# Expanding gated rows over all 128 rows of TensorE's array instead of 32

### What does this kernel compute?

```
py = off[:, :, 0] + (ky + row - 1);   px = off[:, :, 1] + (kx + column - 1)
corners = [(y0, x0, (1-wy)*(1-wx)), (y0, x0+1, (1-wy)*wx), (y0+1, x0, wy*(1-wx)), (y0+1, x0+1, wy*wx)]
val = sum over corners of  gather(x, clip(yy)*W + clip(xx)) * (weight * valid)
y = einsum('bckhw,ock->bohw', val * 2*sigmoid(mod), reg_w)
```

### Which lines change?

Every expansion uses all 128 rows of the array. The moving operand is the whole of `gated_rows` and no longer the lane's 32 partitions; the stationary operand is a slice of a larger `row_of`, which has one [128, 128] matrix for every lane and block, with zeros in the rows of the three other lanes. The products with the other lanes' rows are products with zeros, so the result is the same. Number and order of the instructions on every engine are unchanged; the two matmuls of an expansion, which read two different groups of 32 rows before, now both read all rows. The load of `row_of` grows from 128 x 1024 to 128 x 4096 floats, from 512 KB to 2 MB.

```diff
-        minus_place = sb("minus_place", [P, 1]); row_of = sb("row_of", [P, BLOCKS, P])
+        minus_place = sb("minus_place", [P, 1]); row_of = sb("row_of", [P, 2 * DENSE, BLOCKS, P])
...
                 for h in range(2):
-                    lane = slice((2 * a + h) * LANE, (2 * a + h + 1) * LANE)
-                    last = nc.tensor.matmul(area[n % 2][:, h], row_of[lane, j], gated_rows[lane], start=True, stop=True)
+                    last = nc.tensor.matmul(area[n % 2][:, h], row_of[:, 2 * a + h, j], gated_rows[:], start=True, stop=True)
                 last.then_inc(rows_spread, 1)
...
-    a["row_of"] = ((p % W)[:, None, None] == row.reshape(1, 8, P)).astype(np.float32)
+    mine = (p // W)[:, None, None, None] == np.arange(2 * DENSE)[None, :, None, None]
+    a["row_of"] = (mine & ((p % W)[:, None, None, None] == row.reshape(1, 1, 8, P))).astype(np.float32)
```

### What does the profiler show before the change?

The page is one execution under the profiler, slowest core; times in us unless marked ns, Lnnn a source line. Parts: engine busy times, 40 slices in busy tenths (PEclk is TensorE's granted clock), DMA queues, the critical chain, the costliest instruction groups (busy, mean ns, idle before and its releaser), DMA issues. The chain is left out here.

```text
span 3083.3 us, 39789 instructions
## 1 busy us (share of the span) xinstructions
PE 2497.4 (81%) x15188; PEld 1140.1 (37%) x15188; DVE 2077.0 (67%) x2023; ACT 956.8 (31%) x1238; POOL 1378.6 (45%) x1094
## 2 busy tenths in 40 slices
PE   3656659888898889888898889863799898998898
PEld 3544522222222222222222222252455555555555
DVE  4223147555865567555865567778899999999995
ACT  2111150222112211222112211165455455454551
POOL 2000017756544565446545564214454554544542
PEclk8787765666566656666566656577899999999999
DMA  9999945543344434443344434123132222322311
GB/s 366 418 429 429 396 132 149 150 121 109 105 114 114 118 97 116 114 114 111 105 112 116 118 98 113 60 104 103 36 81 55 85 65 58 87 63 68 82 52 55
DMA packets 273068, 417.51 MB, mean 135 GB/s; under 512 B 148292, under 2 KB 223044, under 8 KB 257008
## 3 DMA queue, kind: packets, MB, share of 16 engines
q1 hardware_dynamic: 225072, 281.13, 26.6%
q0 software_dynamic: 47936, 135.56, 15.7%
HBM read 348.18 MB, written 68.33 MB: 135 GB/s over the span
## 5 line engine op out<-in xcount | busy, mean ns | idle before, releaser
L448 POOL DMA_INDIRECT gath<-table,idx x896 | 878.2, 980 | 683.2 <-DVE idx L614 351.9
L768 PE MATMUL p_y<-share,zt 128*64 128x512 f32 x1024 | 500.8, 1085 | 38.4 <-DVE share L651 38.2
L651 DVE TENSOR_TENSOR share<-p_wide,colhat 128x1024 f32<-128x1024 f32 x128 | 156.4, 1222 | 445.7 <-PE p_wide L759 445.6
L668 DVE TENSOR_TENSOR gath<-gath,p_stat 128x1792 f32<-128x1792 f32 x128 | 257.5, 2012 | 27.7 <-DMA gath<-table,idx 27.7
L759 PE MATMUL p_wide<-gated_rows,row_of 32*128 32x512 f32 x512 | 250.7, 1074 | 19.8 <-ACT colhat L525 19.8
L1400 PE MATMUL p_state<-xt,tri_early 128*128 128x512 f32 x512 | 235.3, 602 | 28.7 <-DVE prod L1283 28.7
L759 PE MATMUL p_conv<-gated_rows,row_of 32*128 32x512 f32 x512 | 254.2, 1088 | 0.0
L291 PE MATMUL acc<-ring,win_a 128*32 128x128 f32 x3072 | 137.8, 348 | 141.8 <-DMA ring<-in_w 123.3
L516 ACT ACTIVATE rowhat<-p_wide,minus_place 128x512 f32<-128x512 f32 x16 | 11.0, 688 | 722.4 <-PE p_wide L731 673.6
L768 PEld LDWEIGHTS p_y<-share,zt 128*64 128x64 f32 x1024 | 77.8, 205 | 415.1 <-issue 269.4
L1166 POOL TENSOR_TENSOR gated<-gated,outw_early 128x512 f32<-128x512 f32 x64 | 134.8, 2107 | 212.9 <-ACT gated L1228 212.9
(11 more groups left out here) (264 smaller groups left out, 3923.2 us busy)
## 6 DMA issues: line engine op xcount, KB each, us to landing
ring<-in_w SPq DMA_DIRECT2D x64, 2304.0 KB, 19.4
hidw<-in_hidw SPq DMA_DIRECT2D x34, 1024.0 KB, 5.0
table<-zt SPq DMA_DIRECT2D x256, 112.0 KB
table<-zt SPq DMA_DIRECT2D x512, 56.0 KB
value<-in_inb_value POOLq DMA_DIRECT2D x16, 1024.0 KB, 7.9
gath<-table,idx POOLq DMA_INDIRECT x896, 2.7
xt<-in_x SPq DMA_DIRECT2D x4, 1024.0 KB, 7.8
resid<-xt SPq DMA_DIRECT2D x32, 128.0 KB, 2.3
```

Of the source, the lines that this page charges most:

```text
L448: nc.gpsimd.indirect_dma_start(out=gath[:, t % SLOTS, k].rearrange("p n c -> p (n c)"), out_offset=None, in_=tables[u], in_offset=bass.Ind ...
L651: tt(share[n % GS][:], area[n % 2][:], colhat[a][:], ALU.mult).then_inc(share_ready, 1)
L668: tt(g, g, w, ALU.mult).then_inc(weighted, 1)
L768: last = nc.tensor.matmul(p_y[h * C:(h + 1) * C], zt[u][:, j // 2, FETCHED + a, j % 2], share[n % GS][:, h], start=(n == 0), stop=False)
```

### How long did it take before?

| | |
|---|---|
| median of 3 runs | 3084.33 us (3082.59 to 3085.57) |
| the profiled execution's own time | 3085.18 us |
| its span | 3083.3 us |
| busy in the span: PE, DVE, POOL, ACT | 2497.4, 2077.0, 1378.6, 956.8 us |
| mean granted clock of TensorE | 0.761 |
| layer 1, steady images (574 to 1862 us) | PE 1108.95 us of 1288 busy, clock 0.62 |
| layer 3 (2218 to 3084 us) | PE 770.74 us of 866 busy, clock 1.00 |

### What was predicted before the run?

TensorE at half clock was taken as the bound, VectorE 7 us behind. Gains of 6.0 us in each of 14 images (85), 8.5 in the last and 0.7 in the first sum to 94: 2990 us, range 2960 to 3033.

### What happened to the run time?

Faster: a run takes 3.5% less time than it did.

The changed kernel takes 2975.25 us, the median of four runs (2973.46 to 2978.07), against 3084.95 for the kernel before on the same chip: a ratio of 0.9645, 95% interval 0.9629 to 0.9662. It is 110 us faster; the prediction said 94 (2990 us, range 2960 to 3033). The profiled execution has a span of 2974.5 us, 108.8 less than the 3083.3 before.

What follows compares the result with a forecast made beforehand.

Steps and rivals of the forecast that it cites:

- The bound: In layer 1's products, TensorE at 1.2 GHz sets the pace at 3.92 us a product, with VectorE 7 us behind.
- Two matmuls at once: Expansion halves ran side by side in 2.01 us; afterwards they cannot, costing 4.0 us at 1.2 GHz.
- The clock: In the products, filling the whole array, even with zeros, raises TensorE from 1.2 to 2.4 GHz.
- A product on TensorE: An expansion at 1.9 us plus two gathers at 0.96 makes 2.86 us, where it was 3.92.
- The products: From expand 0 to `spread_rows` in each image: 56.6 us against 63.05, built on VectorE as the next bound.
- First share: Start of an image's products: VectorE's first share comes 2.0 us after expand 0, 1.26 before.
- VectorE's own work: VectorE's work from first to last share of an image's products, without its waits: 52.6 us.
- the loss behind `place`: TensorE idles during VectorE's index computation and its clock falls; 1.0 us charged, between nothing and 3 us.
- The head: Between an image's products and the next: length kept at 35.95 us, with 0.4 us charged for clock shifts.
- Last and first image: Last image gains 8.5 us as VectorE's waits go; the first nets 0.7 us after the larger load.
- The 3 us charged for the constant's load: At the start of layer 1, TensorE waits for 1.5 MB more of `row_of`: 3 us charged to the first image.
- First rival: In every product the clock stays at 1.2 GHz: 5.9 us instead of 3.92, 3550 us total; 7 in 100.

Runs made afterwards that it cites:

- the run with one tap: Changed kernel with products 0 to 7 on all 128 rows and products 8 to 15 back on the 32-row lanes; 3013.96 us.
- 32 rows with filling: 32-row expansions plus unused full-array matmuls: changed kernel, behind expansions and in the pause, 2957.66 us; kernel before, also in the head, 2887.63 us.
- The run with 64 rows: Changed kernel with each half of an expansion on the 64 rows of its tap instead of 128, one after the other; 3436.09 us.

### Why the prediction held, and where its steps missed

- **The bound.** That TensorE at half clock set the pace is shown: 4.6 us less work for VectorE gained 1.3 to 1.5 an image in the kernel before, and its waits grew by 2.9.
- **Two matmuls at once are given up.** Shown: 1.91 us a pair at 2.4 GHz after, 1.06 for the packed pair at the same clock. That matmuls in different row groups run concurrently is what the Trainium skill says ("TensorE: Matmul & The Clock Gate", section "Part 3: Packing small matmuls — row/col tiling"); these two numbers agree with it. That 32 rows alone take as long as 128 stands on the same page of the Trainium skill, in the section "Why this matters for your kernels"; the trace has it for 64 rows, 3.71 us a pair at half clock against 3.72 for a pair on 128 (1261.85 to 1265.57 in the run with one tap). The packing was no guide to the sign here, since the clock gave more than it.
- **The clock.** Shown, as far as the prediction needs it: at 64 rows 0.50 in spite of unbroken work, at 128 rows 1.00, also again behind the pause, at 32 rows with filling 1.00. Rows of zeros do count. It is no full rule: a clock that was high stayed so over half-filled expansions in six of sixteen images with 64 rows (up to the pause) and in four of fourteen with one tap packed (to the end). What half-filled work never did is bring it back.
- **A product on TensorE.** 2.86 forecast, 2.92 measured.
- **The products, 56.6 forecast, 56.21 measured.** First share 2.0 against 2.11; VectorE's own work 52.6 against 51.8; the loss behind `place` 1.0 against 1.22; the last gather 1.0 against 1.06. The 0.8 too many in VectorE's work is the mis-sized term: I took it as span less the waits listed, so short gaps of about 0.1 us around shares that had to wait for TensorE were counted as work. They went with the waits.
- **The head.** 0.4 us charged for a clock that might fall at other moments; in the changed kernel 0.01. This and the 0.8, less 0.4 by which the three other terms of the products came out longer, make 6.0 an image into 6.9, over fourteen images 12 of the 16 us that were missed. The charge wasn't idle, though: in six of the other runs heads of 37.3 us or more show the very 1.4. That the changed kernel's heads all stayed at 35.9 was luck in part: the prediction expected it because the idle spell and the convolution stay, and the same head came out longer in those runs.
- **Last and first image.** 8.5 forecast and 9.6 measured; 0.7 forecast and 3.1 - 1.1 = 2.0 measured. The 3 us charged for the constant's load came out in one execution (2.9); in the changed kernel's it was 1.1, by z products that ran at a higher clock and a constant that landed 0.6 us earlier. That part, too, was luck.
- **First rival.** Its clock and so its sign are excluded; its price, 3550, was too high by some 75 us, because the convolution's 2.0 us a matmul isn't that of an expansion, 3.71 / 2 = 1.86: a product at half clock costs 5.61, not 5.9. The run with 64 rows lies another 39 us lower, since six of its images began at the high clock, 6.5 us less in each.
- **Not in the sum.** Layer 0 later by 2.05 us and the layers behind shorter by 2.65, of which nothing here says more than that they differed between two executions.

What stays open: why a given kernel's heads settle on 35.9, or on 37.3, or go through several lengths. The rows show which z products ran at the low clock, and that shifting the products by a microsecond can change it; no run here controlled it except by removing the idle time. Open, too, is why a high clock lasts over half-filled expansions in some images and falls in others.

### What carries over to other kernels?

Where TensorE is busy without a pause and its clock is still at half, look at the shape column of its rows: matmuls that leave rows of the array out can cost more in clock than packing them gains, and full-array work among them, even of no use, brought the clock back here. Then count what is bound next before hoping for the whole factor; here 3.92 us a product became 2.92 on TensorE, but only 6.9 of a possible 16 us an image came through, because VectorE was 7 us behind. A gain made in one stage can vanish in the next one when the clock falls at another moment, so compare the stages one by one, not only the total.

### What did the runs show of the hardware?

- TensorE's clock stayed at 0.50 through 40 us of matmuls without a gap, while half of the rows were left out in two thirds of the time (3.71 of 5.61 us a product), and at 1.00 through 1200 us with pauses of up to 1.2 us, when full-array matmuls stood in every image's idle times.
- The same mixture of matmuls on half of the rows and gathers ran at 1.00 for 15 us where the clock was high as it began (1077 to 1092), and packed 32-row pairs and gathers for 24 us (701 to 725); from 0.50 neither brought it up.
- Matmuls whose result nobody reads, in idle time ahead of useful ones, halved the time of the latter: 1.05 us instead of 2.0 for a convolution matmul.
- The same head, with the same instructions, took 35.9, 37.3, 38.6 or 39.4 us; in the longer ones more of the z products ran at the low clock.
